# Moving the products with C from VectorE to GpSimd, and the B diagonals the other way, in a Mamba layer's scan

### What does this kernel compute?

```python
u, res = split(x @ W_in); u = silu(conv4(u) + conv_b)
delta_r, Bm, Cm = split(u @ W_x, [64, 80])
delta = softplus(delta_r @ W_dt + b_dt);  A = -exp(A_log)
deltaA   = exp(delta[l,d] * A[d,n])
deltaB_u = delta[l,d] * Bm[l,n] * u[l,d]
h = deltaA[t] * h + deltaB_u[t];  y[t,d] = sum_n h[d,n] * Cm[t,n]      # scan over t
y = (y + u * D) * silu(res);  out = y @ W_out
```

### What does the change do?

A new POOL stage, `pmul`, multiplies a quad's states by C in place, after the quad's last states are saved; DVE's product and its two output buffers are gone, and the two buffers of states become four. The diagonals of steps 1 to 7 are made by DVE. The first state of each pair takes its carry as the scan's initial value, and its first decay is computed rather than zero, so that its two one-column matmuls fall away; the second state keeps them. The sum over the states, the gate and the stages for res move by a slot or so.

```diff
-        self.AH = [v(BF16, 4 * 512) for _ in range(2)]
-        self.AP = [v(BF16, 4 * 512) for _ in range(2)]
+        self.AH = [v(BF16, 4 * 512) for _ in range(4)]
...
     def lagging(self, P):
         if P % 2 == 0 and P >= 2:
             j, dc, p = self.unpair(P - 2)
-            out += [("cmul", j, dc, p // 2), ("carry", j, dc, p // 2)]
-        if P % 2 == 1 and P >= 3:
-            j, dc, p = self.unpair(P - 3)
+            out += [("carry", j, dc, p // 2), ("pmul", j, dc, p // 2)]
+        if P % 2 == 0 and P >= 4:
+            j, dc, p = self.unpair(P - 4)
             out.append(("ysum", j, dc, p // 2))
...
-        if P % NPAIR == 2 and P >= NPAIR:
+        if P % NPAIR == 3 and P >= NPAIR:
             j, dc, _ = self.unpair(P - NPAIR)
             out.insert(0, ("gate", j, dc))
...
     def slot(self, j, dc, p):
+        if p == 2 and g + 1 < NSTEP * DC:
+            out.append(("ddiag",) + divmod(g + 1, DC))
         if p == 3 and g + 1 < NSTEP * DC:
-            out.append(("ddiag",) + divmod(g + 1, DC))
-        if p == 4 and g + 1 < NSTEP * DC:
             out.append(("res",) + divmod(g + 1, DC))
-        if p == 5 and g + 1 < NSTEP * DC:
-            out.append(("rsilu",) + divmod(g + 1, DC))
...
+        if p == 4 and g + 1 < NSTEP * DC:
+            out.append(("rsilu",) + divmod(g + 1, DC))
...
     def pe_b(self, j, dc, p):
-                            start=True, stop=tb > 0)
-                if tb == 0:
+                            start=True, stop=tb > 0 or h == 0)
+                if tb == 0 and h:
...
     def pe_ysum(self, j, dc, k):
-        t.wait_ge(*self.cmul.ready(j, dc, k))
+        t.wait_ge(*self.product_ready(j, dc, k))
         for i in range(4):
-            inst = t.do.matmul(self.PS[4][:], self.IDEN[:], self.tile512(self.AP[Q % 2], i),
+            inst = t.do.matmul(self.PS[4][:], self.IDEN[:], self.tile512(self.AH[Q % 4], i),
...
     def dve_scan(self, j, dc, p):
-        if Q >= 2 and p % 2 == 0:
-            v.wait_ge(*self.state.nth(Q - 1))
-            v.wait_ge(*self.cmul.nth(Q - 1))
+        if Q >= 4 and p % 2 == 0:
+            v.wait_ge(*self.mm.ready("ysum", *self.unquad(Q - 4)))
...
-        v.do.tensor_tensor_scan(out=self.AH[Q % 2][:, p % 2 * 1024:p % 2 * 1024 + 1024], data0=self.AA[P % 4],
-                                data1=self.PSB[P % 2][:], initial=0.0, op0=ALU.mult,
+        v.do.tensor_tensor_scan(out=self.AH[Q % 4][:, p % 2 * 1024:p % 2 * 1024 + 1024], data0=self.AA[P % 4],
+                                data1=self.PSB[P % 2][:], initial=self.HST[:, n:n + 1], op0=ALU.mult,
...
-    def dve_cmul(self, j, dc, k):
...
-        v.do.tensor_tensor(out=self.AP[Q % 2], in0=self.AH[Q % 2], in1=self.ACB[:, k * 2048:(k + 1) * 2048],
-                           op=ALU.mult).then_inc(*self.cmul.done(j, dc, k))
+    def pool_pmul(self, j, dc, k):
+
+        g, Q = self.G, self.quad(j, dc, k)
+        g.wait_ge(*self.scan.ready(j, dc, 2 * k + 1))
+        g.wait_ge(*self.state.ready(j, dc, k))
+        g.wait_ge(*self.cbd[k].ready(j, k))
+        g.do.tensor_tensor(out=self.AH[Q % 4], in0=self.AH[Q % 4], in1=self.ACB[:, k * 2048:(k + 1) * 2048],
+                           op=ALU.mult).then_inc(*self.pmul.done(j, dc, k))
+
+    def dve_diag(self, j, n):
+        v = self.V
...
+        for tb in range(NSUB):
+            col = (tb * NST + n) * 128
+            inst = v.do.tensor_scalar(out=self.ADG[j % 2][:, col:col + 128], in0=self.IDEN[:],
+                                      scalar1=self.ABT[j % 2][:, tb * 32 + n:tb * 32 + n + 1], scalar2=None, op0=ALU.mult)
+        inst.then_inc(*self.diag.done(j, n))
...
     def act_decay(self, j, dc, p):
-            a.do.activation(out=self.AA[P % 4][:, h * 512 + 1:h * 512 + 512], in_=self.ADEL[g % 3][:, 1:512], func=AF.Exp, bias=0.0,
+            a.do.activation(out=self.AA[P % 4][:, h * 513:h * 512 + 512], in_=self.ADEL[g % 3][:, h:512], func=AF.Exp, bias=0.0,
...
-    def pool_diag(self, j, n):
...
```

More of the change, by code:

```diff
@@ L285, in signals @@
         self.znorm = s("z_norm_done", A)
-        self.diag = s("b_diag_done", G)
-        self.diag0 = s("b_diag_first_chunk", V)
-        self.cmul = s("c_mul_done", V)
+        self.diag = s("b_diag_done", V)
+        self.pmul = s("c_mul_by_pool_done", G)
         self.bmm = s("b_matmul_done", T)
@@ L366, in stages_a @@
         end = (last + 1) * DC * NPAIR
-        for off in (0, 1, 2):
+        for off in (0, 1, 2, 3):
             out += self.lagging(end + off)
@@ L744, in pe_b @@
         t.wait_ge(*self.wtd[g % 2].ready(j, dc))
-        t.wait_ge(*self.diag_ready(j, 2 * p + 1))
+        t.wait_ge(*self.diag.ready(j, 2 * p + 1))
         if P >= 2:
@@ L938, in vector_program @@
         v.wait_ge(*self.dve.ready("dcl"))
-        parts = {"cdiag": self.dve_cdiag, "wmul": self.dve_wmul, "scan": self.dve_scan, "cmul": self.dve_cmul,
+        parts = {"cdiag": self.dve_cdiag, "wmul": self.dve_wmul, "scan": self.dve_scan,
                  "gate": self.dve_gate, "diag": self.dve_diag}
@@ L996, in dve_cmul @@
-    def dve_cmul(self, j, dc, k):
[L997 to L1001, removed]
-        v.do.tensor_tensor(out=self.AP[Q % 2], in0=self.AH[Q % 2], in1=self.ACB[:, k * 2048:(k + 1) * 2048],
-                           op=ALU.mult).then_inc(*self.cmul.done(j, dc, k))
+        if j:
+            v.wait_ge(*self.state.ready(j - 1, dc, p // 2))
+        else:
+            v.wait_ge(*self.pool.ready("hst0"))
@@ new lines, in dve_scan, with product_ready @@
+        n = dc * NST + 2 * p
+        v.do.tensor_tensor_scan(out=self.AH[Q % 4][:, p % 2 * 1024:p % 2 * 1024 + 1024], data0=self.AA[P % 4],
+                                data1=self.PSB[P % 2][:], initial=self.HST[:, n:n + 1], op0=ALU.mult,
+                                op1=ALU.add).then_inc(*self.scan.done(j, dc, p))
+    def product_ready(self, j, dc, k):
+        return self.pmul.ready(j, dc, k)
+    def pool_pmul(self, j, dc, k):
[5 more added lines that the diff above has]
+                           op=ALU.mult).then_inc(*self.pmul.done(j, dc, k))
@@ new lines, in dve_diag @@
+    def dve_diag(self, j, n):
+        v = self.V
+        v.wait_ge(*self.ev[self.bank_of[("btr", j)]].ready("btcopy", j))
+        if j >= 2:
+            v.wait_ge(*self.bmm.ready(j - 2, DC - 1, n // 2))
+        if j == 1:
+            for i in range(4):
+                v.wait_ge(*self.cds[i].ready(12 + i))
+        for tb in range(NSUB):
[3 more added lines that the diff above has]
+        inst.then_inc(*self.diag.done(j, n))
@@ L1298, in act_btcopy @@
         if j >= 2:
-            a.wait_ge(*self.diag_ready(j - 2, NST - 1))
+            a.wait_ge(*self.diag.ready(j - 2, NST - 1))
         a.do.activation(out=self.ABT[j % 2], in_=self.PS[b][:, 0:128], func=AF.Copy, bias=0.0,
@@ L1474, in gpsimd_program @@
         for i in range(4):
-            e.memset(self.AA[i].rearrange("p (h t) -> p h t", h=2)[:, :, 0:1], 0.0).then_inc(*self.pool.done("first0"))
+            e.memset(self.AA[i][:, 512:513], 0.0).then_inc(*self.pool.done("first0"))
         e.memset(self.AHALO, 0.0).then_inc(*self.pool.done("halo0"))
@@ L1483, in gpsimd_program @@
             e.dma_start(out=dst[:], in_=src[:]).then_inc(*self.wcast["wx"].done())
-        parts = {"lnmath": self.pool_lnmath, "lnnb": self.pool_lnnb, "ucopy": self.pool_halo, "diag": self.pool_diag,
+        parts = {"lnmath": self.pool_lnmath, "lnnb": self.pool_lnnb, "ucopy": self.pool_halo, "pmul": self.pool_pmul,
                  "carry": self.pool_carry, "ctime": self.pool_ctime,
@@ L1646, in pool_carry @@
         else:
-            last = self.AH[Q % 2].rearrange("p (n t) -> p n t", n=4)[:, :, 511:512]
+            last = self.AH[Q % 4].rearrange("p (n t) -> p n t", n=4)[:, :, 511:512]
             g.do.tensor_copy(out=dst, in_=last).then_inc(*self.state.done(j, dc, k))
@@ L1816, in sp_cload @@
         if j:
-            y.wait_ge(*self.cmul.ready(j - 1, DC - 1, k))
+            y.wait_ge(*self.product_ready(j - 1, DC - 1, k))
         src = self.crow[j % 2, 4 * k:4 * k + 4, :].rearrange("n t -> (n t)").partition_broadcast(128)
```

### What did one profiled run look like?

One profiled execution on the slowest core, in us unless ns is written; L12 is line 12 of the kernel. 1 busy time (PEld: TensorE's weight loads), 2 busy tenths in 40 slices (PEclk: granted clock), 3 DMA queues, 4 the chain that ended last, 5 costly groups with the idle time before them and its releaser, 6 DMA issues.

```text
span 4821.1 us, 77830 instructions; the slowest of 8 cores (4798.0 to 4821.1 us)
## 1 busy us (share of the span) xinstructions
PE 3585.3 (74%) x24776; PEld 1808.4 (38%) x24776; DVE 3645.7 (76%) x3146; ACT 2879.1 (60%) x4221; POOL 1211.3 (25%) x2717
## 2 busy tenths in 40 slices
PE   1668778878877777877886787766576998777777
PEld 0334334434433444433443443333233443333333
DVE  2399999999999999999999999996376221145664
ACT  1477778777778778877777776764354222223332
POOL 0011411232142141142114214100366221122232
PEclk9788889889888989888988998877788999888889
DMA  7543352133233224213213322302453123122222
GB/s 148 125 81 86 83 149 92 49 107 106 64 94 107 69 66 127 70 56 114 94 55 97 118 61 66 90 25 82 136 170 136 62 71 118 57 88 101 92 90 82
DMA packets 310286, 443.91 MB, mean 92 GB/s; under 512 B 122144, under 2 KB 204352, under 8 KB 309248
## 3 DMA queue, kind: packets, MB, share of 16 engines
q1 hardware_dynamic: 303536, 399.99, 26.7%
q0 software_dynamic: 6352, 38.95, 3.9%
HBM read 363.36 MB, written 93.45 MB: 95 GB/s over the span
## 4 chain that ended last, share of the span: by engine, by line
PE 29%; DVE 21%; issue 20%; ACT 15%; POOL 9%; DMA 4%; DVEq 1%; SPq 1%; POOLq 0%; ACTq 0%
DVE arena L992 10%; PE ps L330 7%; PE psb L330 6%; DVE arena L1002 6%; POOL arena L1588 5%; ACT arena L1327 4%; ACT L1327 3%; PE ps L776 3%; PE psb L753 3%; PE psb L906 2%; ACT L1280 2%; PE psb L850 1%; POOL arena L1710 1%; DMA arena<-xres_h 1%; PE ps L788 1%
## 5 line engine op out<-in xcount | busy, mean ns | idle before, releaser
L992 DVE TENSOR_TENSOR_SCAN arena<-arena,psb 128x1024 bf16<-128x1024 f16 x1024 | 2306.8, 2271 | 40.7 <-POOL arena L1648 23.7
L1327 ACT ACTIVATE arena<-arena,aneg 128x511 f16<-128x511 bf16 x2048 | 1352.5, 712 | 669.5 <-DVE arena L992 664.7
L753 PE MATMUL psb<-arena 128*128 128x128 bf16 x8192 | 814.0, 234 | 650.0 <-DVE arena L992 637.2
L753 PEld LDWEIGHTS psb<-arena 128*128 128x128 bf16 x8192 | 555.2, 101 | 990.9 <-issue 955.8
L330 PE MATMUL ps<-arena 128*128 128x512 bf16 (+1 forms) x3200 | 814.2, 402 | 125.1 <-DMA arena<-win_p 93.5
L776 PE MATMUL ps<-arena,idenr 128*128 128x512 bf16 x2048 | 655.6, 452 | 90.9 <-DVE arena L1002 88.6
L1002 DVE TENSOR_TENSOR arena<-arena 128x2048 bf16<-128x2048 bf16 x513 | 650.0, 1267 | 0.2 <-DVE arena L992 0.2
L330 PEld LDWEIGHTS ps<-arena 128*128 128x128 bf16 (+1 forms) x3200 | 324.2, 105 | 493.2 <-issue 214.2
L330 PE MATMUL psb<-arena 128*128 128x512 bf16 x1536 | 401.3, 414 | 39.9 <-ACT arena L1455 28.1
L758 PE MATMUL psb<-arena,idenr 128*128 128x1 bf16 x4096 | 410.8, 170 | 0.0
L1648 POOL CAST arena<-arena 128x4 f32<-128x4 bf16 x385 | 74.5, 194 | 1206.3 <-DVE arena L992 1206.1
(11 more groups left out here) (163 smaller groups left out, 4278.8 us busy)
## 6 DMA issues: line engine op xcount, KB each, us to landing
arena<-xres_h SPq DMA_DIRECT2D x160, 512.0 KB, 4.5
arena<-win_p SPq DMA_DIRECT2D x256, 256.0 KB, 3.0
arena<-wout_p SPq DMA_DIRECT2D x128, 512.0 KB, 4.0
arena<-x SPq DMA_DIRECT2D x64, 512.0 KB, 4.5
arena<-cdiag_p SPq DMA_DIRECT2D x128, 256.0 KB, 3.7
xres_h<-arena SPq DMA_DIRECT2D x64, 512.0 KB, 3.0
arena<-crow SPq DMA_DIRECT2D x32, 512.0 KB, 4.0
xres_h<-arena POOLq DMA_DIRECT2D x32, 512.0 KB, 3.1
```

Source lines behind the costliest of these rows:

```text
L753: inst = t.do.matmul(bank[:, tb * 128:(tb + 1) * 128], self.tile128(self.AWT[g % 2], tb), self.ADG[j % 2][:, col:col + 128], start=True, s ...
L992: v.do.tensor_tensor_scan(out=self.AH[Q % 2][:, p % 2 * 1024:p % 2 * 1024 + 1024], data0=self.AA[P % 4], data1=self.PSB[P % 2][:], initial ...
L1327: a.do.activation(out=self.AA[P % 4][:, h * 512 + 1:h * 512 + 512], in_=self.ADEL[g % 3][:, 1:512], func=AF.Exp, bias=0.0, scale=self.ANEG ...
```

### How fast was the old version?

| | |
|---|---|
| measured time (median of 3) | 4828.88 us |
| profiled execution | 4822.66 us; span of its slowest core 4821.1 us |
| first scan to last scan, about | 275 to 3330 us of the span |
| busy share of the span | PE 74%, DVE 76%, ACT 60%, POOL 25% |
| scans (DVE) | x1024, 2271 ns each |
| product of a quad with C (DVE) | x513 in the page, 1267 ns mean, 1196 ns median |
| diagonal on POOL (steps 1 to 7) | x448, 678 ns mean, 597 ns median |
| diagonal on DVE (step 0) | x64, 245 ns |
| residual add on POOL, 128x1024 f32 | x32, 2342 ns shortest |
| one-column carry matmuls (PE) | x4096, 410.8 us busy |
| granted PE clock, 1960 to 2350 us | 0.87 |

### What was expected?

The prediction took GpSimd to become the bound: 4829 us before, less 100 for shorter units, plus 190 for diagonals and products shutting each other out and 20 for other waits, gives 4940 us, range 4670 to 5200.

### Faster or slower?

New time over old: 0.968, so faster.

The changed kernel took 4678.68 us (median of 4), against 4828.93 us for the kernel before in the same comparison: a ratio of 0.968, 95% interval 0.966 to 0.970. It is faster by 3.2%. Some executions of every kernel are disturbed and take some per cent longer, and the times and ratios of the experiments are of the undisturbed ones.

What follows compares the result with a forecast made beforehand.

Steps and rivals of the forecast that it cites:

- VectorE sets the pace before, and gets rid of the products: Stage of the scans: VectorE, busy 370 of 390 us, sets the pace; its own work falls to about 20 us a unit.
- A GpSimd product takes 4.5 us: Product with C on GpSimd: 2048 columns at the residual add's rate, about 4.5 us each, 18.1 us a unit for four.
- GpSimd paces every unit at 23.1 us at best: Every unit of the scans: GpSimd's products, other work, waits and 0.4 us shut out by VectorE make 23.1 us at best.
- 23.1 us a unit are about 100 us less than now: Stage of the scans: 128 units at 23.1 us take 2957 us, against about 3055 us before, about 100 us less.
- VectorE's diagonals and GpSimd's products shut each other out, 190 us: Last two units of a step: diagonals wait for products, about 4.5 us for each of 6 quads in 7 steps, 190 us.
- VectorE's delta*u product, which follows ScalarE's softplus, waits for GpSimd, 20 us in all: VectorE's delta*u product also waits for GpSimd's products; 20 us added for waits elsewhere that four buffers don't absorb.
- The prediction's way to the other side: VectorE gets in between products, bf16 no slower than f32: units stay 22.7 us, about 4680 us; faster by over 2%: 0.23.

### Why was the prediction wrong?

The prediction said 4940 us (4670 to 5200), slower by over 2%; the kernel took 4678.7 us against 4828.9 us. The time lies inside the range, near its foot, and the direction is wrong. A unit below is one of 16 parts of a step, and there are 8 steps; the last two units of a step, 14 and 15, hold the diagonals.

The main cause of the measured outcome: with the products on GpSimd, VectorE, which set the pace of the scans, has 5 us of products less to do in a unit, and a unit without diagonals takes 22.0 us in place of 24.6 (means of units 0 to 13; most of the gain is in units 8 to 13, 24.9 to 20.8 us). The diagonals give back 18.8 us a step in the last two units. Per step that is 14 x 2.56 - 18.8 = 17 us, 102 us over steps 1 to 6; the last step, which makes no diagonals, gains 39 us and the first nothing, in the profiles of the slowest cores. That gain stands only because the change also sets the matmuls of res a slot earlier, and their silu right behind the silu of the convolution: with these two put back the changed kernel was 3.2% slower than the kernel before (ratio 1.032), with their move alone the kernel before became 0.9% faster (0.991), and with both it is 3.2% faster (0.968).

- *VectorE sets the pace before, and gets rid of the products: right in the main.* With the products left on VectorE, and the diagonals and the scan's initial value as in the change, the kernel took 4906.7 us, 1.6% more than before. In units 8 to 13 of the kernel before, VectorE also waited 1.8 us a unit for ScalarE's softplus, which the prediction did not read.
- *A GpSimd product takes 4.5 us: the mis-sized term.* It was put to a 1024-column residual add in f32 (2.35 us; twice that is 4.7 us, not 4.5); in bf16, 2048 columns took 4.06 us. In the prediction's sum that is 0.44 x 4 x 128 = 225 us. With 4.06 us alone the sum would have been about 4715 us, faster by 2.4%.
- *GpSimd paces every unit at 23.1 us at best (products, 3.6 us of other work, 1.4 us of waits): the step that failed.* Units without diagonals took 22.0 us on the mean, and units 8 to 13 took 20.2 us where nothing disturbed them, with 2.1 us of other work on GpSimd. With half the product on GpSimd units 8 to 13 stayed at 20.6 us on the mean, so it does not pace them. Outside the units with diagonals, GpSimd was the bound only where it also does residual adds: units 4 and 7 fell from 25.5 and 28.2 us to 20.4 and 21.4 us in that run.
- *23.1 us a unit are about 100 us less than now: a wrong reading.* The prediction took the stage before as 3055 us; by the starts of its scans it was 3122 us, 24.4 us a unit, so its own step was worth 165 us. With 3122 us and the measured 22.0 us a unit its sum is about 4733 us, faster by 2%.
- *VectorE's diagonals and GpSimd's products shut each other out, 190 us: right in mechanism and nearly in size.* Units 14 and 15 take 36.5 and 32.0 us where the units before them take about 20.5, 27.5 us a step, 193 us over seven. With the diagonals of six steps left out the kernel took 192 us less, 180 us of them in those units. Four diagonals took 4.54 us beside a product and 0.71 us without one. The Trainium skill, SBUF — State Buffer, section "SBUF: two separate sides", has some of VectorE's instructions share a pair of ports with GpSimd under an exclusive lock that the loser waits out whole. The trace agrees: halving the product to 2.1 us brought the longest diagonal from 4.5 to 2.6 us.
- *VectorE's delta*u product, which follows ScalarE's softplus, waits for GpSimd, 20 us in all: the mechanism right, and its conditions missed.* The prediction took this as a small rest, and did not read the diff's lines on res and its silu at all. In units 6 to 13 the silu of res, moved behind that of the convolution, saves ScalarE two table loads of 1.283 us. Softplus is done as the last scan of a unit ends, and the delta*u product (0.43 us) goes just ahead of GpSimd's. With res and its silu in their old place it waited for ScalarE 175 us in all against 45, and ran 195 us against 95; units 8 to 13 rose from 20.8 to 25.5 us. Of that run's loss of 314 us, 212 us stand where the table loads rise from two to four a unit, and 102 us where they stay two, so the place of the res matmuls counts too; the run does not separate the two. Seven of the eight res matmuls left out had a like effect: VectorE came 1 us too early, a delta*u product took 3.84 us (251 us in all against 95), and units 8 to 13 took 24.1 us.

The prediction's way to the other side ended at 4680 us, 1 us from the measured time, by luck: it had every unit at 22.7 us, and the 16 units of a step took from 19.5 to 36.5 us on the mean.

What stays open: what sets 20.2 us in units 8 to 13. TensorE's order shows as a 1.0 us wait in the trace, but the run that took it away by leaving out res matmuls ran into GpSimd's product, at a lower granted clock (0.83 to 0.90 against 0.98 to 1.00). And what the scan's initial value costs: with the first state's carry given back to TensorE's one-column matmuls the kernel took 25 us less, of which some 10 us are seen in the profiles, core by core.

### What carries over to other kernels?

When work moves to GpSimd, list VectorE's instructions that the trace shows held up by GpSimd's (here two-input bf16 products, 3.8 us for 0.4, and small multiplies by a column scalar, 4.5 us for 0.7; in the kernel after no scan took over 2.35 us), and see for each which of the two engines arrives first: a 0.4 us instruction that arrives late costs the length of the GpSimd instruction, here 4 us. So what feeds such an instruction, even ScalarE's table loads two stages earlier, becomes critical, and taking away a wait elsewhere can make the kernel slower. Read every reordered line of a diff as a change of its own, and undo it alone before the gain is credited to the part that gives the change its name.

### What was not expected of the hardware?

- GpSimd's two-input product in bf16 took 2123 ns for 1024 columns and 4061 ns for 2048; its f32 add of 1024 columns took 2346 ns in the same kernels. The Trainium skill, GPSIMD Engine Reference, section 3.1, gives 4497 ns for an f32 add of 2048; no run here has that shape.
- A scan whose initial value is read from memory took 2329 ns, with a constant 2271 ns.
- A kernel with less TensorE work was slower (4825.0 against 4678.7 us).
- The granted clock was 0.71 of the full 2.4 GHz in the stretch of the diagonals, so that part of it ran at 1.2 GHz; TensorE was busy 47% of it. In units without diagonals, with TensorE 85% busy, it was 1.00.
